# Plain sums of a graph network: node-tile numbers for four groups at once, four staging slots, rows of 592 bytes, skipped empty runs

### What is the reference?

```python
def _segment_sum(src, seg, n):
    return jax.ops.segment_sum(src, seg, n)

# third layer, twice
h_self = x @ W1[i] + b1[i]
h_nb = x @ W0[i] + b0[i]
agg = jax.ops.segment_sum(h_nb[edge_src], edge_dst, num_segments=n)
x = jnp.concatenate([h_self, agg], axis=-1) @ W2[i] + b2[i]
x = x / jnp.std(x, axis=-1, ddof=1, keepdims=True)

# fourth layer
messages = x[src] @ W + b
out = jax.ops.segment_sum(messages, dst, num_segments=num_nodes)
deg = jax.ops.segment_sum(jnp.ones((dst.shape[0],), dtype=x.dtype), dst, num_segments=num_nodes)
out / jnp.clip(deg, 1.0, None)[:, None]
```

### What does the change do?

The rows of `edge_rows` shrink from 320 to 296 bfloat16, and the key moves next to the data. In `expand_rows` there are four slots for the built rows and for the loaded node numbers (the one-hot matrices still alternate between two), and TensorE loads 32 node-tile numbers for four groups in place of 8 for each group. The plan adds 1,048,576 to the index of each run that doesn't exist, and to the base node of its slot; the gathers get a bound, beyond which an index is skipped. Before, such indices were cut to the last row of the table or read rows that no one-hot matched.

```diff
@@ -42,10 +42,12 @@
 S_GROUPS = -(-S_MAX // (SUPER * 4)) * 4
 S = S_GROUPS * SUPER
 assert (E + NT * (P - 1 + SPARE)) // P <= T and S % (2 * GROUP) == 0
-ROW_W = 320
+ROW_W = 296
 DEG = 3 * D
-KEY = ROW_W // 2 - 1
+KEY = DEG // 2 + 1
 ROW_END = T * P
+NO_ROW = 1 << 20
+STAGES = 4
 E_ROWS = P
 SORT_COLS = 13
 SORT_STEPS = -(-E // (2 * SORT_COLS * P))
...
...
@@ -432,6 +436,7 @@
                 done(nc.vector.tensor_copy(plan.runs_t[:], plan.ps_turn[0:NT, 0:NT]))
                 before(plan.row[:], plan.edges[:], plan.first[:])
                 done(nc.vector.tensor_reduce(plan.total[:], plan.runs_t[:], AX, ALU.add))
+                done(nc.vector.tensor_copy(plan.run_count[:], plan.total[:]))
                 rounded_up(plan.supers[:], plan.blocks_i[:], plan.total[:], P)
                 dve.sem_inc(run_given, 1)
 
@@ -455,6 +460,9 @@
                 done(nc.vector.tensor_scalar(out=plan.node_first[:], in0=g.ones[0:NT, :],
                                              scalar1=g.part_no[0:NT, :], scalar2=float(P),
                                              op0=ALU.mult, op1=ALU.mult))
+                done(nc.vector.tensor_scalar(out=plan.run_end[:], in0=g.ones[0:NT, :],
+                                             scalar1=plan.run_count[:], scalar2=plan.first[:],
+                                             op0=ALU.mult, op1=ALU.add))
                 dve.sem_inc(run_given, 1)
 
                 halves = "p (h s) -> p h s"
@@ -471,6 +479,15 @@
                 done(nc.vector.tensor_scalar(out=plan.super_tile[:], in0=plan.super_base[0:1, :],
                                              scalar1=1.0 / P, scalar2=None, op0=ALU.mult))
                 dve.sem_inc(run_given, 1)
+                dve.wait_ge(run_product, 6)
+                done(nc.vector.scalar_tensor_tensor(
+                    out=plan.no_run[:].rearrange(halves, h=2), in0=plan.run_no[:].rearrange(halves, h=2),
+                    scalar=1.0 / RUN, in1=b.ps_t[:, :, 0:S // 2], op0=ALU.mult, op1=ALU.subtract))
+                done(nc.vector.tensor_scalar(out=plan.no_run[:], in0=plan.no_run[:], scalar1=-0.5,
+                                             scalar2=float(NO_ROW), op0=ALU.is_ge, op1=ALU.mult))
+                done(nc.vector.tensor_tensor(plan.super_base[:], plan.super_base[:], plan.no_run[:], ALU.add))
+                done(nc.vector.tensor_tensor(plan.run_no[:], plan.run_no[:], plan.no_run[:], ALU.add))
+                dve.sem_inc(run_given, 1)
 
                 def reach_runs(q, r):
 
@@ -492,8 +509,8 @@
                         if r == 1:
                             reach_runs(q + 1, 0)
                 dve.wait_ge(run_starts_used, S // GROUP)
-                done(nc.vector.tensor_scalar(out=plan.run_row_i[:], in0=plan.run_row[:], scalar1=float(ROW_END),
-                                             scalar2=0.0, op0=ALU.min, op1=ALU.max))
+                done(nc.vector.tensor_scalar(out=plan.run_row_i[:], in0=plan.run_row[:], scalar1=0.0,
+                                             scalar2=None, op0=ALU.max))
                 dve.sem_inc(run_given, 1)
 
             @block.tensor
@@ -523,15 +540,16 @@
                     pe.wait_ge(run_given, n + 1)
                     nc.tensor.matmul(plan.ps_col[0:NT, 0:1], earlier[0:NT, 0:NT], column[:], start=True, stop=True)
                     nc.tensor.transpose(plan.ps_turn[0:NT, 0:NT], square[:], ident).then_inc(run_product, 1)
-                for n, given in enumerate((plan.slot_t, plan.step_t, plan.node_first)):
+                for n, given in enumerate((plan.slot_t, plan.step_t, plan.node_first, plan.run_end)):
                     pe.wait_ge(run_given, n + 3)
                     for h in range(2):
-                        last = nc.tensor.matmul(b.ps_t[0:P if n == 2 else NT, h, 0:S // 2], given[:],
+                        last = nc.tensor.matmul(b.ps_t[0:P if n >= 2 else NT, h, 0:S // 2], given[:],
                                                 plan.of_super[:, h * (S // 2):(h + 1) * (S // 2)],
                                                 start=True, stop=True)
                     last.then_inc(run_product, 1)
 
-                pe.wait_ge(run_given, 6)
+                pe.wait_ge(run_given, 7)
+
                 def find_starts(i, q, r):
                     pe.wait_ge(runs_reached, q + 1)
                     if not (isinstance(i, int) and i == 0):
...
@@ -907,7 +925,10 @@
     at = 2 * node
     g.parts = take(NT * DEG // 2).bitcast(BF16).rearrange("p (n w) -> p n w", n=NT)
     g.node_onehot_t = take(GROUP * P).bitcast(BF16).rearrange("p (r k e) -> p r k e", r=2, k=GROUP)
-    g.row_build = g.acc_flat[:, 0:GROUP * ROW_W].rearrange("p (r k w) -> p r k w", r=2, k=GROUP)
+    build = STAGES * GROUP * ROW_W // 2
+    g.row_build = g.acc_flat[:, 0:build].rearrange("p (r k w) -> p r k w", r=STAGES, k=GROUP)
+    g.spread_ids = g.acc_flat[:, build:build + STAGES * GROUP * P // 2].bitcast(BF16)\
+        .rearrange("p (r e) -> p r e", r=STAGES)
     g.rest = g.acc_flat[:, 0:NT * D].rearrange("p (n d) -> p n d", d=D)
     at = 2 * node
     g.run_ring = take(4 * SUPER * RUN * ROW_W // 2).rearrange("p (r k w) -> p r k w", r=4, k=SUPER)
@@ -1930,11 +1951,20 @@
     rows = g.row_build.bitcast(BF16)
     with ExitStack() as ctx:
         ps_rows = ctx.enter_context(nc.psum_tensor("ps_rows", [P, GROUP, 512], F32, allow_name_mangling=True))
-        with phase(nc, "rows_loaded0", "rows_loaded1", "load_begun", "onehot_t_ready", "expanded", "tails_set",
-                   "kept0", "kept1", "keyed", "stored0", "stored1", "store_begun") as (
-                block, rows_loaded0, rows_loaded1, load_begun, onehot_t_ready, expanded, tails_set,
-                kept0, kept1, keyed, stored0, stored1, store_begun):
-            rows_loaded, stored = (rows_loaded0, rows_loaded1), (stored0, stored1)
+        with phase(nc, "ids_loaded0", "ids_loaded1", "ids_loaded2", "ids_loaded3", "load_begun", "onehot_t_ready",
+                   "expanded", "tails_set", "kept0", "kept1", "keyed", "stored0", "stored1", "stored2", "stored3",
+                   "store_begun") as (
+                block, ids_loaded0, ids_loaded1, ids_loaded2, ids_loaded3, load_begun, onehot_t_ready,
+                expanded, tails_set, kept0, kept1, keyed, stored0, stored1, stored2, stored3, store_begun):
+            ids_loaded = (ids_loaded0, ids_loaded1, ids_loaded2, ids_loaded3)
+            stored = (stored0, stored1, stored2, stored3)
+            ROUNDS = 2 * STEPS // STAGES
+
+            def load_ids(act, q, r):
+
+                act.dma_start(g.spread_ids[:, r, :],
+                              g.dloc_row_dram[0:1, bass.ds(q * (GROUP * P), GROUP * P)]
+                              .to_broadcast([P, GROUP * P])).then_inc(ids_loaded[r], 16)
 
             def keep_half(engine_copy, half, r):
 
@@ -1946,38 +1976,38 @@
                 def copy(to, given):
                     return nc.scalar.activation(to, given, ACT.Copy)
 
-                for r in range(2):
-                    load_dloc_rows(nc, g, act, 0, r, r, rows_loaded[r])
+                for r in range(STAGES):
+                    load_ids(act, r, r)
                 act.wait_ge(tails_set, 2)
-                with act.Fori(0, STEPS) as i:
-                    for r in range(2):
-                        q = i * 2 + r
+                with act.Fori(0, ROUNDS) as i:
+                    for r in range(STAGES):
+                        q = i * STAGES + r
                         act.wait_ge(stored[r], (i + 1) * 16)
                         copy(g.row_build[:, r, :, KEY], g.far_key[:, bass.ds(q * GROUP, GROUP)]).then_inc(keyed, 1)
                         act.wait_ge(expanded, q * 2 + 1)
                         keep_half(copy, 0, r).then_inc(kept0, 1)
                         act.wait_ge(onehot_t_ready, q + 1)
                         act.sem_inc(load_begun, 1)
-                        load_dloc_rows(nc, g, act, 0, q + 2, r, rows_loaded[r])
-                for r in range(2):
-                    act.wait_ge(rows_loaded[r], 16 * (STEPS + 1))
+                        load_ids(act, q + STAGES, r)
+                for r in range(STAGES):
+                    act.wait_ge(ids_loaded[r], 16 * (ROUNDS + 1))
 
             @block.tensor
             def _(pe):
                 pe.sem_inc(kept0, 1)
                 pe.sem_inc(kept1, 1)
                 pe.sem_inc(keyed, 1)
-                with pe.Fori(0, STEPS) as i:
-                    for r in range(2):
-                        q = i * 2 + r
-                        node_tiles = load_node_tiles(nc, g, mybir.EngineType.PE, q)
+                with pe.Fori(0, ROUNDS) as i:
+                    node_tiles = load_node_tiles(nc, g, mybir.EngineType.PE, i, size=STAGES * GROUP)
+                    for r in range(STAGES):
+                        q = i * STAGES + r
                         pe.wait_ge(onehot_t_ready, q + 1)
                         for half, kept in enumerate((kept0, kept1)):
```

(45 more changed lines are left out.)

### What did one profiled run look like?

The page is one execution under the profiler, slowest core; times in us unless marked ns, Lnnn a source line. Parts: engine busy times, 40 slices in busy tenths (PEclk is TensorE's granted clock), DMA queues, the critical chain, the costliest instruction groups (busy, mean ns, idle before and its releaser), DMA issues. The chain is left out here.

```text
span 19521.4 us, 242492 instructions
## 1 busy us (share of the span) xinstructions
PE 8572.7 (44%) x55493; PEld 7168.9 (37%) x55494; DVE 10961.4 (56%) x21349; ACT 1796.7 (9%) x4271; POOL 10712.0 (55%) x10611
## 2 busy tenths in 40 slices
PE   0016100244444444453454456555345644563455
PEld 0005100244443344443444445555224522451245
DVE  8996000355555555554555566666545654665466
ACT  0000000000000000000000011111231033113300
POOL 2467775377773777747777547777104600550065
PEclk9999999555555555555555566666556755775576
DMA  0000000334443343433443433333578857875787
GB/s 7 0 1 2 1 1 12 82 104 104 104 103 68 104 104 104 104 68 103 104 105 104 80 94 99 99 99 99 136 216 243 225 149 216 250 188 158 216 252 187
DMA packets 1641217, 2192.86 MB, mean 112 GB/s; under 512 B 402376, under 2 KB 1130626, under 8 KB 1640584
## 3 DMA queue, kind: packets, MB, share of 16 engines
q0 software_dynamic: 446720, 1015.63, 22.1%
q1 hardware_dynamic: 970140, 765.62, 11.9%
q10 hardware_dynamic: 223920, 407.73, 7.7%
HBM read 1442.46 MB, written 475.96 MB: 98 GB/s over the span
## 5 line engine op out<-in xcount | busy, mean ns | idle before, releaser
L1372 POOL DMA_INDIRECT arena<-gat_table,idx_stage x5280 | 5219.3, 989 | 2383.1 <-issue 1659.4
L2058 POOL DMA_INDIRECT arena<-edge_rows,idx_stage x1728 | 1633.9, 946 | 4003.7 <-ACT idx_stage L2046 3523.2
L1300 PE MATMUL ps_sum<-arena 128*128 128x100 f32 x14080 | 3080.7, 408 | 499.6 <-DVE arena L1680 414.6
L1300 PEld LDWEIGHTS ps_sum<-arena 128*128 128x128 f32 x14080 | 2918.5, 316 | 568.3 <-issue 568.3
L1295 DVE TENSOR_TENSOR acc<-acc,ps_sum 128x100 f32 x7040 | 1808.5, 257 | 1449.6 <-issue 458.9
L1256 POOL DMA_INDIRECT arena<-kv_table,idx_stage x1760 | 1756.9, 998 | 764.4 <-issue 562.9
L1978 PE MATMUL ps_rows<-arena 128*128 x5280 | 1385.3, 444 | 1758.3 <-issue 1413.5
L1487 PE MATMUL ps_dst<-arena 128*128 x5280 | 757.3, 189 | 2626.5 <-DVE arena L1286 2397.8
L591 POOL DMA_INDIRECT edge_pairs<-pair_stage,place_stage x1664 | 1593.4, 958 | 508.2 <-issue 508.2
L2078 PE MATMUL ps_sum<-arena 128*128 128x96 bf16 (+1 forms) x20736 | 1335.1, 242 | 972.7 <-DVE acc L2111 913.9
L2078 PEld LDWEIGHTS ps_sum<-arena 128*128 128x128 bf16 x20736 | 1263.5, 120 | 1045.4 <-DVE acc L2111 984.8
(11 more groups left out here) (287 smaller groups left out, 9936.6 us busy)
## 6 DMA issues: line engine op xcount, KB each, us to landing
edge_rows<-acc SPq DMA_DIRECT2D x660, 640.0 KB, 3.5
dloc_rows<-dloc_row_dram ACTq DMA_DIRECT2D x1555, 256.0 KB
arena<-arena SPq DMA_DIRECT2D x660, 400.0 KB
arena<-gat_table,idx_stage POOLq DMA_INDIRECT x5280
arena<-kv_table,idx_stage POOLq DMA_INDIRECT x1760
arena<-edge_rows,idx_stage POOLq DMA_INDIRECT x1728
edge_pairs<-pair_stage,place_stage POOLq DMA_INDIRECT x1664, 2.1
gat_table<-arena SPq DMA_DIRECT2D x42, 350.0 KB
```

The costliest lines, as they stand in the source:

```text
L1300: last = nc.tensor.matmul(ps_sum[:, k // 4, (k % 4) * P:(k % 4) * P + width], onehot[:, r, k, :], rows[:, r, k, 0:width], start=True, stop ...
L1372: nc.gpsimd.indirect_dma_start(out=g.gat_ring[:, r, k, :], out_offset=None, in_=g.gat_table[:, :], in_offset=bass.IndirectOffsetOnAxis(ap= ...
L2058: nc.gpsimd.indirect_dma_start(out=bf16_ring[:, r, k].rearrange("p s w -> p (s w)"), out_offset=None, in_=g.edge_rows[:, :], in_offset=bas ...
```

### What were the times without the change?

| | before |
|---|---|
| median of three runs | 19,524.16 us |
| the profiled execution | 19,523.07 us |
| its span | 19,521.4 us |
| TensorE matmul busy | 8,572.7 us (44%) |
| VectorE busy | 10,961.4 us (56%) |
| ScalarE busy | 1,796.7 us (9%) |
| GpSimd busy | 10,712.0 us (55%) |
| issues of stores to `edge_rows` | 660 of 640.0 KB |
| gathers from `edge_rows` | 1,728 |

### What was predicted before the run?

It took DMA work to bound the expansion and GpSimd the gathering: 19,524 us, less 570 (expansion) and 75 (skipped runs), plus 20 (planning, bounds checking), gives about 18,900 us, range 18,600 to 19,200 us.

### Did it help?

Slower: a run takes 2.7% more time than it did.

The changed kernel takes 20,061.8 us (median of four runs, 20,052.42 to 20,068.19) against 19,526.26 us before, measured beside it: a ratio of 1.0274, 95% interval 1.0256 to 1.0292. It is slower by 536 us. The profiled execution took 20,052.42 us, its span is 20,050.5 us.

The account below looks back on a forecast made before the run.

Parts of the forecast that it names:

- both waits: Expansion: TensorE's wait for node-tile numbers and ScalarE's for stores, spread out, giving 3.4 us per group, 570 us less altogether.
- Nothing covers that: Expansion: no other work overlaps TensorE's load of eight node-tile numbers after each group's last matmul; 2.14 us idle as "issue".
- the idle time: Expansion: TensorE stands idle 2.66 us per group of 4.26 us, beside 2.1 us of work.
- The wait for the store of two groups earlier: Expansion: ScalarE also waits for this store, which four slots would spread out; no size of its own given.
- The limits named for the rest: Expansion: eviction loops allow about 2.6 us per group; DMA work of about 3.0 us becomes the limit.
- The narrower rows: Expansion: 592 instead of 640 bytes bring DMA work from 3.15 to about 3.0 us per group; nothing gained in gathering.
- The skipped runs: End of each gathering pass: skipping indices that all point at one row wins about 25 us, 75 us in three.
- The bound's check: Gathering: assumed to leave 0.95 us per gather unchanged; 20 us allowed for more planning and some bounds checking.
- The rival: Expansion stores: 592-byte writes double DMA time, 5 us per group; with dearer bounds check about 20,000 us; chance of slower 0.09.

### Why was the prediction wrong?

It forecast 18,900 us; the kernel went to 20,061.8 us from 19,526 us, the other way and outside the range.

The main cause of the slowdown is where TensorE's node-tile numbers are loaded. All 32 numbers of four groups are now loaded in one stretch of 10.3 us, and that hides the evictions of one group only; the next three groups wait for evictions, 2.56 us apart. The loading itself is not shorter than four loads of 8 (10.3 us in both kernels), but the rest of a cycle of four groups grows from 6.7 to 10.1 us, about 560 us over 165 cycles, against the 554 us that the three expansions lost. With loads of 8 ahead of each group put back in the changed kernel, it took 19,491 us, 0.9973 of the kernel before; with loads of 32 put alone into the kernel before, that kernel took 20,418 us, 1.0443 of its time; with the 32 numbers at the new place but in four short loads, it took 20,143 us.

- **The step that failed**: "with the numbers loaded once for four groups and four slots, both waits are spread out", hence 3.4 us per group instead of 4.26. The first of the three expansions measured 1,125.6 us over 220 groups, 5.12 us. The sum had no price for a load: above the DMA limit of 3.0 us it left 0.4 us per group, 1.6 us for four, for loads still open and queues not quite full, and the load of 32 took 10.3 us. In quiet stages, and for the first load of an expansion, it cost 0.24 us a number: 1.92 us for 8, 3.80 us for 16, 7.54 us for 32. The view of the tensor that the numbers come from would have shown that before the prediction; I had read only TensorE's idle time as "issue", which doesn't say what the sequencer did.
- **"Nothing covers that"** was wrong too. The load covered something: the evictions of the group before, which in the load looked at ended 0.2 us after it. And the idle time was overstated: 2.66 us per group is a mean that holds 344.8 us ahead of the first matmuls of the passes, and 2.1 + 2.66 us is more than the 4.26 us that a group takes. Between the groups TensorE stood idle 2.16 us (500 us less 246.3 us of matmuls, over 117.5 groups). Of that about 0.46 us would have stayed as a wait for ScalarE and VectorE, as the bursts behind the long loads show (a group every 2.56 us, with 2.1 us of matmuls in it).
- **The wait for the store of two groups earlier** did not limit the kernel before. With loads of 8, four slots and rows of 592 bytes together shorten a pass only from 940.4 to 933.7 us. They help where groups come in bursts: with loads of 32, a pass takes 1,125.6 us with the slots and the narrow rows, 1,224.8 us without both.
- **The limits named for the rest were about right but out of reach**: 2.6 us for the eviction loop (measured 2.56), and 3.0 us for the DMA engines (3.24 us per group with no numbers loaded, the kernel at 18,829 us in one run).
- **A load for two groups** is no middle way: with 16 numbers loaded for two groups the changed kernel took 20,440 us (one run), more than with 32 for four. Half of that loss is the open eviction, half an extra of 2.7 us on the load whose cause is open.
- **The narrower rows** bring no less DMA time. The store queue's share, 49.1% of 500 us at 117.6 groups, was 2.09 us per group; after, 45.4% at 97 groups is 2.34 us, with 7.5% fewer bytes. The Trainium skill, page "DMA: Bandwidth & Descriptors", section "How a descriptor splits into AXI transactions", counts extra bus beats for a descriptor whose read starts off a 256-byte boundary; rows of 592 bytes do that more often than rows of 640. The direction agrees, 2.34 against 2.09 us. Bursts alone don't explain it: with loads of 8 put back, and the groups spread evenly again, the narrow rows still took 2.20 us (52.3% of 500 us at 119 groups), and wide rows in bursts, with loads of 32 alone in the kernel before, took 2.04 us (36.8% at 90 groups). No run separates the narrower rows from the four slots. It did not cost time on the whole.
- **The skipped runs** were sized well: I took 75 us, and the gathering shows about 82 us with the narrower rows' part. **The bound's check** I put at no more than 20 us in the sum; it measured 72 us (47 to 100 us) when added alone to the kernel before (0.946 to 0.998 us per gather, 1,728 gathers). Together these two nearly cancel.
- **The rival** that I gave for a slower end, doubled DMA time of the stores, was not what happened either (2.34 us per group, where doubling needed about 4 us). That the time came out near its 20,000 us is chance.

### What carries over to other kernels?

Before merging small loads into registers, read how long one takes and for how many numbers: if the price is per number, merging saves little, and it moves the whole price to one place. Part of a wait in a tight loop of several engines is free, as far as another engine's work lies under it; gathering four waits into one leaves that work open three times. Keep register loads spread between the groups, or take the numbers out of the loop altogether, which is where the large gain is here (with fixed tiles and no numbers loaded the changed kernel took 1,233 us less, in one run, as a bound). Here skipping empty indices paid only where the skipped transfers had been the limit, since GpSimd spends its 1.0 us on a gather that moves nothing.

### What did the runs show of the hardware that was not expected?

- A load of numbers into TensorE's registers took 0.24 us a number in quiet stages and as the first load of an expansion (1.92 us for 8, 3.80 us for 16, 7.54 us for 32), and VectorE's loads the same (0.95 us for 4, 1.83 us for 8). In the expansion an extra comes on top: 2.9 us for the first of four loads of 8 (4.85 us), nothing for the next three (1.92 us); 2.7 us for 16 numbers (6.56 us), 2.6 us for 32 (10.28 us), 0.3 to 1.1 us for the loads of 8 in the kernel before (2.2 to 3.0 us). What it waits for is open: it starts as matmuls, evictions and stores are still under way, and no run separates them. How busy the DMA engines are is not enough to explain it: with loads of 8 put back in the changed kernel their share is 0.94 and the extra about 0.7 us, with 16 numbers for two groups it is 0.59 and the extra 2.7 us.
- The check of a bound adds 0.05 us to each gather (0.946 to 0.998 us), and a gather whose indices are all skipped takes GpSimd as long as a full one: 39 in 50 us both in the middle of a pass and where the DMA engines are at 0.03.
- The share that a queue takes is no fixed price for its bytes. The loads of the node numbers took 1.04 us of 16 engines per group before (24.5% of 500 us at 118 groups) and 1.74 us with loads of 8 put back in the changed kernel (41.2% at 118 groups), for the same bytes and with no loss of time; the two queues together reach a share of 1.13 with no numbers loaded. Why is open.
